# Three attention layers on eight cores: the low part of the keys of both heads in one VectorE operation in layers 1 and 2

**Profiler page.** One profiled execution on the slowest core, in us unless ns is written; L12 is line 12 of the kernel. 1 busy time (PEld: TensorE's weight loads), 2 busy tenths in 40 slices (PEclk: granted clock), 3 DMA queues, 4 the chain that ended last, 5 costly groups with the idle time before them and its releaser, 6 DMA issues. The chain is left out here.

```text
span 114.7 us, 3983 instructions; the slowest of 8 cores (112.9 to 114.7 us)
## 1 busy us (share of the span) xinstructions
PE 100.6 (88%) x1412; PEld 80.3 (70%) x1412; DVE 105.1 (92%) x356; ACT 93.8 (82%) x255; POOL 85.6 (75%) x145
## 2 busy tenths in 40 slices
PE   5698969999997999999999999999999997689400
PEld 0235547976896877879798989787897976578300
DVE  5656988899999999999999999999999999989991
ACT  5365996999899998989898898998898987668730
POOL 6730498189999989798877899797999576597470
PEclk9999999999999999999999999999999999999955
DMA  4589200000000000000000000000000000000000
GB/s 84 97 137 289 86 0 6 0 6 6 0 3 6 0 0 6 0 0 6 0 9 3 0 6 0 6 0 0 0 6 0 6 3 3 6 0 0 0 3 0
DMA packets 1435, 2.23 MB, mean 19 GB/s; under 512 B 336, under 2 KB 1032, under 8 KB 1416
## 3 DMA queue, kind: packets, MB, share of 16 engines
q1 hardware_dynamic: 1336, 1.90, 7.2%
q10 hardware_dynamic: 80, 0.09, 0.4%
HBM read 1.99 MB, written 0.00 MB: 17 GB/s over the span
## 5 line engine op out<-in xcount | busy, mean ns | idle before, releaser
L401 POOL TENSOR_TENSOR probs<-expd,rsum_own 120x480 f32<-120x480 f32 (+1 forms) x36 | 32.6, 926 | 1.4
L412 POOL TENSOR_TENSOR rstd<-var_eps,minus_half 120x4 f32<-120x4 f32 (+1 forms) x18 | 17.2, 958 | 7.4 <-ACT var_eps L562 7.3
L514 ACT ACTIVATE y_hi<-y_ps 128x480 f16<-128x480 f32 (+1 forms) x36 | 18.5, 539 | 4.9 <-PE y_ps L941 3.7
L994 PE MATMUL s_ps<-y_hi,q_hi 128*128 128x80 f16 x198 | 21.3, 205 | 0.1
L994 PE MATMUL s_ps<-y_lo,q_hi 128*128 128x80 f16 x198 | 21.4, 205 | 0.0
L418 POOL TENSOR_SCALAR normed<-o_sb,neg_mean,rstd 120x128 f32<-120x128 f32 x44 | 19.5, 457 | 2.1 <-POOL rstd L412 2.1
L691 DVE TENSOR_TENSOR y_lo<-y_ps,y_hi 128x480 f16<-128x480 f32 (+1 forms) x32 | 18.3, 607 | 1.9 <-ACT y_hi L514 1.7
L734 DVE TENSOR_TENSOR pt_lo<-pt_ps,pt_hi 120x480 f16<-120x480 f32 (+3 forms) x25 | 19.6, 808 | 0.5 <-ACT pt_hi L540 0.2
L994 PEld LDWEIGHTS s_ps<-y_hi,q_hi 128*128 128x128 f16 x198 | 18.5, 101 | 1.8 <-ACT y_hi L514 0.9
L994 PEld LDWEIGHTS s_ps<-y_lo,q_hi 128*128 128x128 f16 x198 | 18.6, 101 | 0.3
L540 ACT ACTIVATE pt_hi<-pt_ps 120x480 f16<-120x480 f32 (+1 forms) x36 | 17.6, 555 | 0.0
(11 more groups left out here) (128 smaller groups left out, 297.8 us busy)
## 6 DMA issues: line engine op xcount, KB each, us to landing
w_in<-in_w SPq DMA_DIRECT2D x2, 256.0 KB, 6.8
x_t<-in_x SPq DMA_DIRECT2D x1, 420.0 KB, 7.0
x_t<-in_x SPq DMA_DIRECT2D x2, 120.0 KB, 4.3
x_t<-in_x SPq DMA_DIRECT2D x1, 240.0 KB, 5.1
read_out_in<-in_read_out SPq DMA_DIRECT2D x1, 180.5 KB, 7.3
w_qk_in<-in_w_qk SPq DMA_DIRECT2D x1, 128.0 KB, 2.3
w_vr_in<-in_w_vr SPq DMA_DIRECT2D x1, 128.0 KB, 3.1
x_t<-in_x ACTq DMA_DIRECT2D x1, 90.0 KB, 3.6
```

Source lines behind the costliest of these rows:

```text
L401: pool.tensor_tensor(probs[:, half * TILES:half * TILES + nt, :, :], expd[:, k % 2, own, :].rearrange("p a (s f) -> p a s f", s=1).to_broa ...
L412: pool.tensor_tensor(rstd[:, k % NORM_BUFS, 0:nt], var_eps[:, k % 2, 0:nt], minus_half[:, 0:nt], ALU.pow).then_inc(rstd_done, 1)
L514: act.activation(y_hi[:, h, 0:cols], y_ps[:, h * 512:h * 512 + cols], ACT.Copy).then_inc(y_hi_copied, 1)
L994: ins = pe.matmul(s_ps[:, t * H * F:(t + 1) * H * F], xs, y, start=(s == 0 and m == 0), stop=(s == SPT - 1 and m == len(parts) - 1))
```

**Timings so far.**

| | us |
|---|---|
| median of 2 runs (116.08 to 117.78) | 116.93 |
| the profiled execution | 116.41 |
| its span, slowest core | 114.7 |
| spans of the eight cores | 112.9 to 114.7 |
| TensorE busy | 100.6 (88%) |
| VectorE busy | 105.1 (92%) |
| ScalarE busy | 93.8 (82%) |
| GpSimd busy | 85.6 (75%) |

**Reference program.**

```python
# per layer: x [B, F=40, 64 or 128], H = 2 heads of 64, three layers
q, k, v = heads(Wq), heads(Wk), heads(Wv)
att = softmax(einsum('bhfd,bhgd->bhfg', q, k) / sqrt(64))
o = relu(einsum('bhfg,bhgd->bhfd', att, v) + x @ Wr.T)
x = (o - mean(o)) * rsqrt(var(o) + 1e-5) * lnw + lnb
...
y = sigmoid(x.reshape(B, 40 * 128) @ Wf.T + bf)
```

**Modification.**

`copy_y_lo(k, first, end)` waits until ScalarE has copied the high part of head `end - 1`, and subtracts for heads `first` to `end - 1`. For units of layers 1 and 2 it is now called once with both heads, where it was called once for each head. An operation then has 128 x 960 elements (128 x 720 in a stream of 3 tiles) where it had 128 x 480 (128 x 360), and it waits for the high part of both heads. Its place in VectorE's order stays the same, and layer 0 is as it was.

```diff
                 if exists(after):
-                    for h in range(1 if pe_subtracts(after) else 0, H):
-                        copy_y_lo(after, h, h + 1)
+                    if layer(after) > 0:
+                        copy_y_lo(after, 0, H)
+                    else:
+                        for h in range(1 if pe_subtracts(after) else 0, H):
+                            copy_y_lo(after, h, h + 1)
```

**Predicted.** It took TensorE, slightly ahead of a nearly level VectorE, as the limit; -0.7 us at most of saved work, little counting, and +0.5 us of lag where it reaches the end gave about -0.1 us: 116.8 us, range 115.6 to 118.4.

**Effect.** The kernel now needs 1.3% more time.

The changed kernel takes 118.23 us (median of 21 runs, 117.12 to 119.23) and the kernel before 117.12 us (20 runs, 115.53 to 117.79): slower, by less than 2%, with a ratio of 1.0128, 95% interval 1.0093 to 1.0164. That is +1.5 us, 1.1 to 1.9. Ratios leave out disturbed executions and those over 1.5% above the fastest of their kernel, which are more of the kernel before's (8 of the 20 lie above that line, and 2 of the 21 after), so the ratio may put the change somewhat high. The two medians are 1.11 us apart. The experiments have few executions each; they are therefore compared by a stretch of the trace that repeats almost exactly.

The account below looks back on a forecast made before the run.

Parts of the forecast that it names:

- The saved work: VectorE, layers 1 and 2: one operation fewer in each of 12 units, about 0.06 us each, 0.7 us at most.
- The sum itself: Whole kernel: -0.7 us at most for saved work, little of it counting, +0.5 us for lag: about -0.1 us.
- Where the wait arises: Units of 4 tiles: joined operation starts about 0.5 us later, for the second high part; units of 3 tiles lose nothing.
- How often it is paid, and what of it counts,: Units of 4 tiles: 0.5 us once or twice, not eight times; VectorE stays behind, later high parts are there already.
- 0.8 us of room: TensorE: low part of the values ended at 82.60, products needing it began at 83.37, so a lag has room.
- the lag that was forecast: VectorE, without gaps to catch up, stays about 0.5 us behind after the wait; +0.5 us where it reaches the end.
- the rival in the prediction: All eight units of 4 tiles pay the wait anew: +2.9 us, 119.8 us; chance 0.09 for slower by over 2%.
- Who sets the pace: Layers 1 and 2: VectorE and TensorE nearly level, TensorE slightly ahead as the limit.

Follow-up runs that it names:

- TensorE's reordering: In layers 1 and 2 TensorE transposes the next inputs before the products with the values; kernel before with it 117.68 us (ratio 1.0011), changed kernel with it 117.96 us (1.0073).

**Why the prediction was wrong.**

The prediction was 116.8 us, no change that can be told; the changed kernel took 118.23 us against 117.12, 1.3% slower by the ratio. The time lies inside the stated range of 115.6 to 118.4 us, but a loss clear of the noise had not been forecast. The main cause is that in the units of 4 tiles VectorE now starts only when ScalarE has copied the high part of the second head. A slot is the time from one `v_lo` (VectorE's low part of the values, once for each unit) to the next, and 12 slots hold all the changed operations. Making the two operations just as late, without joining them, lengthened these 12 slots by 1.06 us (64.68 to 65.74); joining them without the wait, with the second head's low part left out, shortened the stretch by 0.28 us (to 64.40). The change as made has both, +0.83 us (65.51), on each of the eight cores.

**The saved work** was put at 0.06 us a unit, 0.7 us at most, "of which little counts while TensorE sets the pace". Joining saved 0.28 us without the wait and 0.23 us with it. The operation itself is as forecast: 1.16 us against 1.21 us for the pair. Joined without the wait, it made six of the twelve slots 0.06 or 0.07 us shorter, and the other six, all between about 50 and 88 us, gained nothing and together grew by 0.1 us: there VectorE's own work did not set the pace, as the prediction says. In the units of 3 tiles joining alone gave 0.08 us for all four, although the operation lasts 0.90 us against 0.96 for the pair. The sum itself is loose: 0.7 us saved and 0.5 us lost make -0.2 us at full size, and how much of each counts was a judgement. The section "The TRN2 errata" of the Trainium skill's page "VectorE: DVE Perf Modes" gives a VectorE operation that reads PSUM 120 cycles and one more for each column at 0.96 GHz. The rows agree within 5% with the estimates that follow from it: 0.651 us for 480 columns where the estimate is 0.625, and 1.154 us for 960 where it is 1.125. By the same estimate the fixed part of an operation saved is 0.125 us, but two neighbours overlap by 0.09 us (2 x 0.65 - 1.21), so the time on the engine's line is less.

**Where the wait arises** was read rightly in kind: in the units of 4 tiles and not in those of 3. Joining in the units of 3 tiles alone cost nothing. But one unit of 4 tiles was read for all eight. In the kernel before, ScalarE ended the second high part 0.26 to 0.57 us after VectorE's first subtraction began in six of them, and before it in the first two, where the joined operation never waits.

**How often it is paid, and what of it counts,** was the step that failed: "VectorE stays behind by that much, and in the next unit the high parts are there already", with 0.5 us for the lag "where it reaches the end", because TensorE was held to set the pace and to have 0.8 us of room. The wait cost 1.1 us, and all of it reached the end. The first payment (0.32 us) and the small one behind it (0.06) are the lag that was forecast; it was then paid anew twice, by 0.43 and 0.29 us. It isn't paid in all eight units of 4 tiles, as the rival in the prediction had it (+2.9 us): in two of the later ones the high parts were there already, as forecast. Two readings were at fault:

- The 0.8 us of room was read in one slot. In the slot after the units of 3 tiles, whose keys take TensorE less time (0.15 us a product in place of 0.20), TensorE had already waited for VectorE's low part of the values in the kernel before: 0.15 us, going on 0.07 us after it ended. So it had in two early slots, for 0.46 and 0.36 us. In the slot after the units of 3 tiles the lag passed to TensorE (0.40 us of waiting), its next keys came late, and VectorE waited 0.39 us more for their high part. Giving TensorE 0.4 us of other work ahead of that wait brought 0.33 us back (65.51 to 65.18), while the same edit left the kernel before where it was (64.68 to 64.66).
- Who sets the pace was read from idle times, and both engines looked full between 50 and 88 us. From 88 to 100 us VectorE was busy for all 12.00 us in the kernel before and TensorE for 10.66: the late part of the kernel is VectorE's, and a lag that enters it reaches the end. From the last of the 12 slots to VectorE's last operation both kernels take 12.93 us. I had not looked there.

In the slot that grew by 0.29 us, 0.20 us is the listed wait. A product of the read-out on VectorE in it also lasted 0.45 us in place of 0.29. It does so in the profiles of all four kernels whose `y_lo` waits for the second head in the units of 4 tiles, and in none of the other four (0.28 or 0.29 us), so it comes with the delay; by what way, I can't explain. Nor was it tried through what engine the steps of 0.29 and 0.32 us pass, or whether anything would remove them.

**What stays open.** The 12 slots explain 0.83 us, the medians are 1.11 us apart, and the ratio is worth 1.1 to 1.9 us. The median span of a core rose by 0.8 to 1.0 us (from 113.5 and 113.7 to 114.5, in executions that did not run side by side), which the 12 slots account for. What is left over comes from outside the changed operations: it shows after the computation, and the time counts the slowest core alone. The issue of the write of the output, before and after, on the slowest core:

```profile
112.60 0.32 SPq L329 DMA_DIRECT2D out_y<-y_out  x1
```

```profile
112.37 0.32 SPq L329 DMA_DIRECT2D out_y<-y_out  x1
```

The spans of these cores end at 114.7 and 116.6: 2.1 us after the issue in the one, and 4.2 us in the other, which had issued its write earlier. Two of eight cores show this after and none before. But the two profiles merely differ there: the same late end stands on one core each in three profiles of kernels that differ in nothing near the end, and in one of the kernel before with TensorE's reordering. Core spans of more than 2 us above the shortest of their kernel, which is what this or a late start makes, are 18% of the changed kernel's 176, and 14% of 64 and 22% of 152 of the kernel before's. So the change is not seen to make it more frequent. Why the write ends late on some cores was not tried.

**What to carry to other kernels.**

Joining two operations joins their waits: set the producer's second end against the consumer's first start, in every unit, before counting the saved operation, which here was worth 0.02 us a unit on average and cost up to 0.4. A lag on an engine without idle time was not made up for later; look for the places where another engine waits for it in every kind of slot, short ones and the last ones too, because the room seen in one slot says nothing of the others: here it was 0.8 us in one and none in another. Where a stretch repeats to a few hundredths of a microsecond on all cores, its length tells apart what the spread of the whole time hides.

**What the runs showed of the hardware.**

On most cores the span ended 1.9 to 2.4 us after VectorE's last operation, with the write of 0.3 KB of output between; on 3 of the 64 cores profiled it ended 2.8 to 2.9 us after, and on 6 of them 3.7 to 4.5 us after.

ScalarE's waits were moved and not removed when their nearest cause was taken away. With its copy of the inputs' high part freed from VectorE's low part of the inputs, its waits for VectorE there (1.7 us) went, its waits for TensorE's keys rose from 0.7 to 2.5 us, and the 12 slots took 65.52 us as against 65.51.

Two neighbouring VectorE subtractions of 480 columns, 0.65 us each, take 1.21 us together, so they overlap by 0.09 us, and a single one of 960 columns takes 1.16 us.
